# A recurrence's sweeps: gate, norm and feed-back by halves of the tokens, and the skip term from ScalarE

## The chip, the cores and the metric

The kernel runs on the 8 cores of one Trainium2 chip, each core with a batch of its own (512 tokens, 128 features), with no traffic between cores. The metric is the device time of the slowest core in microseconds. TensorE's granted clock is given as a share of 2.4 GHz (0.5 is 1.2 GHz).

## The reference, cut to what matters

Four layers, each `x = x + attn(norm(x)) * silu(ffn(norm(x)))`. The change touches layer 0: its attention is a nonlinear recurrence in which each token's output is fed back into the next token's input, and its ffn is a mixture of eight experts.

```
def step(carry, inp):                     # scanned over the 512 tokens
    state, y_prev = carry
    xBC_t, dt_t, z_t = inp
    xBC = silu(xBC_t + y_prev @ W_rxbc.T)
    dtr = silu(dt_t + y_prev @ W_rdt.T)
    x_t, Bv, Cv = parts of xBC            # 256, 128, 128
    dt = softplus(dtr + dt_bias)
    state = state * exp(dt * A) + dt * x_h * B
    y = (state * C).sum(-1) + D_param * x_h      # the last term is the skip term
    g = y * silu(z_t)
    yn = g * rsqrt(mean(g * g) + EPS) * norm_w
    return (state, yn), yn @ W_out.T
```

## The kernel before, in words

**Sweeps.** `recurrence` (line 574) does not step token by token. It sweeps over all 512 tokens at once with the fed-back y of the sweep before, and does seven sweeps: 0 and 1 in bf16 (`start`, "low"), 2 to 6 in f32. Sweep 0 starts from y = 0. If the last change of y is not small, a loop of further sweeps follows; it is not entered here. Tokens lie along the free dimension, in four chunks of 128 (`CK`).

**One sweep.** TensorE feeds y back (`feed_back`, line 664): for each of four outputs `PRE` (B, C and two halves of x) the weights `w_r`, split into one bf16 part (sweep 1), three (sweeps 2 and 3) or two (4 to 6), times `Yb`, for row half h = 0, then the small dt products, which need both halves, then h = 1. VectorE and ScalarE make dt and `lda` = dt * A; POOL multiplies `upto` by `lda` into `lda_upto` for four chunks (line 809); TensorE sums these (`log_decays`, line 697), and ScalarE's exponentials are the decays within a chunk. ScalarE applies silu to the four outputs, TensorE transposes B and x and multiplies B by C (`Gm`). VectorE makes `dt_end`, `dtx`, `dtxe` (lines 974 to 981). TensorE makes the three chunk states (line 726), VectorE chains them (`state`, `state_decayed`) among the products decay x Gm (`GM`, line 998).

**Behind the states**, which is what the change rewrites, the work is cut by j, the two row halves of the 256 channels, each with all 512 columns in a PSUM bank. TensorE makes the exponents of the decay since the chunk's start (line 738, 64 rows at a time, into banks 2 and 3), ScalarE their exponentials `E` (line 873). `own_chunks(j)` (line 744) writes the skip term as a product with `d_diag`, the diagonal matrix of D_param (line 748), into bank j and adds dtx x GM chunk by chunk (line 754). The past-chunk products S x C go over banks 2 and 3 (line 763). VectorE multiplies by E (line 1014), adds bank j (line 1018), multiplies by `zs` (line 1020); ScalarE squares (line 888); TensorE sums both j in one bank (line 770); ScalarE takes logarithm and exponential (lines 891, 893); VectorE scales to y (line 1025, or 1027) and, in f32 sweeps, subtracts the kept sum `Y` (line 1031; 1034 in the last sweep). POOL adds that difference to `Y` in the next sweep (`keep`, line 797).

**Order.** Each engine's program is written out by hand; waits are semaphore counts (`need`). The mixture's products, 68 of them ("units"), one 128x128x512 f32 product each (first 36 "up", then 32 "down"), are put into TensorE's queue at five places of each sweep by the table `FILL` (line 538): head (behind the feed-back), cross (behind the decays), own (in `own_chunks(0)`, behind the skip products), tail (behind `own_chunks(1)`), after (behind the mean products). ScalarE's `hidden` (line 836), VectorE's `weigh` (line 918) and POOL's `add_expert` (line 803) follow from where units end: `newly_weighable`. POOL also multiplies the picked inputs `xe` in sweep 0 (line 791).

**Setup.** `setup_stage` (line 203) loads weights, norms, projects, and mixes a butterfly matrix in 14 groups of four products: `make_mats` (ScalarE for even groups, POOL for odd), `mix` on TensorE (line 247), `move` on VectorE (line 255). ScalarE also copies `w_r` (line 417), makes the first hidden inputs (line 508) and `zs`. Two products give the rows of a position bias (line 377) behind the last group; ScalarE copies them (line 429), and SyncE stores them (line 286), the stage's last DMA, which it awaits before the stage's barrier.

## Time and profile before

| | us |
|---|---|
| runs of the kernel before: median of 3 (lowest, highest) | 522.45 (520.54, 526.47) |
| the profiled execution | 525.22 |
| its span on the slowest core, core 3 (all cores: 512.4 to 523.1) | 523.1 |
| busy in the span: PE, DVE, ACT, POOL | 442.8, 335.8, 294.0, 184.9 |
| setup, from the span's start to the first operation of sweep 0 | 58.8 |
| the seven sweeps, to the output product | 208.5 |

PE is TensorE's products, PEld its weight loads, DVE is VectorE, ACT ScalarE, POOL GpSimd, SPq the DMA queue of SyncE. One f32 product shows as two records. A line of a window gives its bounds and length, the busy time (instructions) of PE, PEld, DVE, ACT and POOL, TensorE's granted clock, the DMA engines' busy share and their GB/s. A timeline line gives start, duration, engine, source line, operation, out<-in, count, and in brackets the idle time before it and what ended it. A duration over several instructions (x8) is from the first's start to the last's end, drain included. The other three layers and the attention of layer 3, in which the span's chain of waits ends, lie behind the sweeps.

### The profile page before, as it was taken

The page shows a single profiled execution, that of the slowest core. Times are in us where ns is not written, and L with a number is a line of the kernel's source. Part 1 is how long each engine was busy: PE and PEld are TensorE (multiplying, and loading weights), DVE is VectorE, ACT ScalarE, POOL GpSimd, SP SyncE. Part 2 cuts the span into 40 slices and gives each one's busy share as a digit, 9 for nine tenths or more (in the row PEclk, how much of TensorE's full clock was granted, in tenths as well). Part 3 has the DMA queues.
Part 4 walks back from the last instruction along what each step waited for, and adds up shares of the span by engine and source line. Part 5 has one row for each costly group of instructions (what it writes and reads, how often), then busy time and mean ns, then how long its engine had stood idle before and what let it go on. Part 6 is the DMA issues. An engine that isn't in the chain of part 4 may idle for free. (4 is left out here: it accounts for less than half of the span.)

```text
span 523.1 us, 8495 instructions; the slowest of 8 cores (512.4 to 523.1 us)
## 1 busy us (share of the span) xinstructions
PE 442.8 (85%) x2866; PEld 261.2 (50%) x2866; DVE 335.8 (64%) x893; ACT 294.0 (56%) x667; POOL 184.9 (35%) x206
## 2 busy tenths in 40 slices
PE   3869469699999989899983885999998688999994
PEld 2547224235636455455541454436665244777772
DVE  4498295565647585757756563568884254888873
ACT  4247652626334261625243464759996455988882
POOL 3233392303013060604107500345620035888740
PEclk9589677799999999999986987999999978888886
DMA  7951006600000000000004763263400024200000
GB/s 195 261 209 46 6 1 205 171 0 0 1 1 0 3 0 1 0 1 1 1 0 89 195 199 129 80 161 85 83 2 2 0 63 128 53 3 2 2 1 21
DMA packets 15024, 31.38 MB, mean 60 GB/s; under 512 B 4884, under 2 KB 9316, under 8 KB 14180
## 3 DMA queue, kind: packets, MB, share of 16 engines
q1 hardware_dynamic: 14980, 30.82, 21.4%
q8 instruction: 25, 0.41, 0.3%
q14 instruction: 19, 0.16, 0.1%
HBM read 28.84 MB, written 1.97 MB: 59 GB/s over the span
## 5 line engine op out<-in xcount | busy, mean ns | idle before, releaser
L1609 ACT ACTIVATE l_sc<-l_sc,l_nmax 128x512 f32<-128x512 f32 (+3 forms) x128 | 81.2, 637 | 13.7 <-DVE l_nmax L1674 13.3
L1674 DVE CUSTOM_DVE_ANT_0 l_sc<-bank,l_gb 128x512 f32<-128x512 f32 (+3 forms) x128 | 72.2, 585 | 14.5 <-PE bank L1551 13.9
L1558 PE MATMUL bank<-ident,l_sc 128*128 128x128 f32 x416 | 74.1, 298 | 4.7 <-ACT l_sc L1609 3.5
L1558 PEld LDWEIGHTS bank<-ident,l_sc 128*128 128x128 f32 x416 | 54.6, 150 | 24.4 <-ACT l_sc L1609 16.5
L1642 POOL TENSOR_TENSOR l_gb<-l_position_bias,l_gate 128x512 f32<-128x512 f32 x56 | 58.6, 1062 | 15.4 <-DVE l_nmax L1674 15.4
L809 POOL TENSOR_TENSOR l_lda_upto<-l_upto,l_lda 128x512 f32<-128x512 f32 x20 | 20.2, 1039 | 117.2 <-DVE l_lda L954 117.2
L1551 PE MATMUL bank<-k_stack,q_stack 96*128 96x512 bf16 (+3 forms) x128 | 46.0, 370 | 0.3 <-DMA k_stack<-l_parts_dram_k 0.3
L1538 DVE COPY l_PT<-bank 128x512 f32<-128x512 f32 (+3 forms) x64 | 37.5, 587 | 3.8 <-PE bank L1558 3.3
L635 PE MATMUL bank<-l_xe,l_position_bias 128*128 128x512 f32 x64 | 34.2, 668 | 0.5 <-POOL l_xe L791 0.5
L1568 PE MATMUL bank<-l_PT,l_vm 128*32 128x128 f32 x832 | 32.2, 296 | 1.8 <-DVE l_PT L1538 1.8
L888 ACT ACTIVATE l_t<-l_g 128x512 f32<-128x512 f32 (+1 forms) x14 | 8.8, 631 | 43.9 <-DVE l_g L1020 43.9
L1536 ACT ACTIVATE l_PT<-bank 128x512 f32<-128x512 f32 (+3 forms) x64 | 31.9, 499 | 0.0
L643 PE MATMUL bank<-l_position_bias 128*128 128x512 f32 x64 | 29.7, 599 | 0.0
L1452 POOL MEMSET l_vm<- 128x2048 f32 x2 | 3.6, 1810 | 67.3 <-POOLq L43 67.3
L1568 PEld LDWEIGHTS bank<-l_PT,l_vm 128*32 128x32 f32 x832 | 23.1, 117 | 7.7 <-issue 5.3
L669 PE MATMUL bank<-l_Yb,l_w_r 128*128 128x512 bf16 x104 | 24.4, 379 | 0.0
L1609 ACT ACTIVATION_READ_ACCUMULATOR l_sc<-l_sc,l_nmax 128x1 f32 x128 | 24.4, 191 | 0.0
L697 PE MATMUL bank<-l_lda_upto,l_after 128*128 128x512 f32 x40 | 20.3, 627 | 2.3 <-POOL l_lda_upto L809 2.0
L998 DVE TENSOR_TENSOR l_GM<-l_decay,l_Gm 128x512 f32<-128x512 f32 (+1 forms) x28 | 22.2, 794 | 0.0
L1631 POOL TENSOR_TENSOR l_gb<-w_rel,w_slope 128x512 f32<-128x512 f32 x16 | 16.2, 1040 | 13.6 <-DVE l_nmax L1674 13.5
L635 PEld LDWEIGHTS bank<-l_xe,l_position_bias 128*128 128x128 f32 x64 | 12.8, 210 | 14.9 <-issue 13.1
L1027 DVE TENSOR_TENSOR l_g<-l_g,l_rs 128x512 f32<-128x512 f32 x10 | 6.9, 688 | 20.4 <-ACT l_rs L893 20.4
(392 smaller groups left out, 934.8 us busy)
## 6 DMA issues: line engine op xcount, KB each, us to landing
l_position_bias<-l_bias_rows_dram SPq DMA_DIRECT2D x16, 448.0 KB, 6.1
l_position_bias<-in_w SPq DMA_DIRECT2D x2, 2048.0 KB
l_xe<-moe_pick SPq DMA_DIRECT2D x1, 2048.0 KB, 8.7
l_position_bias<-moe_coef SPq DMA_DIRECT2D x1, 2048.0 KB, 9.0
l_share<-l_share_dram SPq DMA_DIRECT2D x4, 512.0 KB, 6.9
q_stack<-l_parts_dram_q SPq DMA_DIRECT2D x2, 864.0 KB
k_stack<-l_parts_dram_k SPq DMA_DIRECT2D x6, 288.0 KB
l_parts_dram_q<-l_parts SPq DMA_DIRECT2D x6, 128.0 KB, 1.7
```

The costliest lines, as they stand in the source:

```text
L635: pe.matmul(bank[:, :], w["w1"][:, e, f * P:(f + 1) * P], w["xe"][:, e, :], start=(e == 0), stop=False)
L643: last = pe.matmul(ps[UP_BANKS[e % 2]][:, :], w["w2"][:, e, f, :], w["h"][:, f, :], start=(f == 0), stop=(f == FT - 1))
L669: last = pe.matmul(ps[n][:, :], w_r[:, part, h, p * P:(p + 1) * P], Yb[:, h, 0:TOK], start=(h == 0 and part == 0), stop=(h == 1 and part = ...
L998: dve.tensor_tensor(GM[:, c, :, :], decay[:, c, :, :], Gm[:, c, :][:, None, :].to_broadcast([P, NHM, P]), ALU.mult).then_inc(s["GM_done"], 1)
L1536: engine.activation(dst, src, ACT.Copy).then_inc(s["act_copied"], 1)
L1538: engine.tensor_copy(dst, src).then_inc(s[copier(n) + "_copied"], 1)
L1551: pe.matmul(ps[SCORE_BANKS[n % NBUF]][:, 0:k], stacks[0][:, g, c, i * P:(i + 1) * P], stacks[1][:, g, c, 0:k], start=True, stop=True).then ...
L1558: last = pe.transpose(ps[TURN_BANKS[n % NTURN]][:, j * P:(j + 1) * P], sc[:, n % RING_TILES, j * P:(j + 1) * P], mem["ident"][:, :])
L1568: last = pe.matmul(ps[OUT_BANK][cols, i * P:(i + 1) * P], vm[:, g, j, cols], PT[:, m % 2, c, j, :], start=False, stop=(g == GROUPS - 1 and ...
L1609: act.activation(sc[:, n % RING_TILES, 0:k], sc[:, n % RING_TILES, 0:k], ACT.Exp, scale=-1.0, bias=nmax[:, n:n + 1], accum_out=rsum[:, i, ...
L1642: pool.tensor_tensor(t["gb"][:, n % n_gate, :], bias(h, i), gate[:, i, h:h + 1].to_broadcast([P, NT]), ALU.mult).then_inc(s["pool_gated"], 1)
L1674: dve.tensor_tensor_reduce(sc[:, n % RING_TILES, 0:k], mem["ps"][SCORE_BANKS[n % NBUF]][:, 0:k], b, 1.0, 3e38, ALU.add, ALU.min, nmax[:, n ...
```

## The change

Behind the states, work is cut by q, the two halves of the tokens (256 columns: chunks 0 and 1, chunks 2 and 3), each with both row halves j side by side in one bank.

- `feed_back(q)` does 256 columns of both h for each output: twice the products, half as wide. dt's products still need both halves.
- `d_diag` is gone. ScalarE copies x scaled by `d_skip` into banks 0 and 1 (four copies of 128x256, behind the decays 2 and 3), and TensorE adds the own-chunk products to it.
- The exponents use full 128-row products with `lda_rep`, a copy of `lda` spread over 64 columns per head, which POOL makes behind `lda_upto`. Half q waits for `dtx` of its own chunks only.
- TensorE's order: own 0, past 0, fill "own", own 1, past 1, fill "tail", mean square 0, fill "after", mean square 1. ScalarE squares half q, waits for its mean, takes logarithm and exponential, then turns to the next half.
- VectorE's order: multiply, add and gate half 0, the same for half 1, then scale half 0, scale half 1.
- `FILL` moves units from "after" and "own" to "head" and "cross"; experts 0 to 6 are weighed in sweeps 3 to 6, and one is left behind the last sweep (before: two).
- Setup: the rows of the bias are made behind the coefficient transposes and behind group 7, ScalarE copies them around `make_mats(8)`; POOL makes all its groups before the bf16 starting weights.

The core of the diff:

```diff
-FILL = {0: dict(cross=1, own=4, tail=3, after=4), 1: dict(head=1, cross=2, own=4, tail=3, after=4), 2: dict(head=1, tail=3, after=6),
-        3: dict(tail=3, after=4), 4: dict(head=1, tail=3, after=4), 5: dict(head=1, tail=3, after=4), 6: dict(head=1, tail=3, after=5)}
+FILL = {0: dict(cross=1, own=4, tail=4, after=3), 1: dict(head=3, cross=2, own=3, tail=4, after=2), 2: dict(head=3, cross=2, own=1, tail=4, after=1),
+        3: dict(head=3, cross=1, own=1, tail=3), 4: dict(head=3, cross=1, own=1, tail=3), 5: dict(head=3, cross=1, own=1, tail=3), 6: dict(head=3, cross=1, tail=3)}
...
                     for n, p in enumerate(PRE):
-                        for part in range(parts):
-                            last = pe.matmul(ps[n][:, :], w_r[:, part, h, p * P:(p + 1) * P], Yb[:, h, 0:TOK],
-                                             start=(h == 0 and part == 0), stop=(h == 1 and part == parts - 1), skip_group_check=True)
+                        for h in range(2):
+                            for part in range(parts):
+                                last = pe.matmul(ps[n][:, HALVES[q]], w_r[:, part, h, p * P:(p + 1) * P], Yb[:, h, HALVES[q]],
+                                                 start=(h == 0 and part == 0), stop=(h == 1 and part == parts - 1), skip_group_check=True)
...
+                need(pe, "rep_done", k, 1)
+                for q in range(2):
+                    need(pe, "dtx_done", k, 2 * q + 2)
+                    for c in range(max(1, 2 * q), 2 * q + 2):
+                        for j in range(2):
+                            heads = slice((c - 1) * NHM + 2 * j, (c - 1) * NHM + 2 * j + 2)
+                            last = pe.matmul(past_bank(q, c, j), m["lda_rep"][:, heads, :].rearrange("p h f -> p (h f)"), m["upto"][:, :], start=True, stop=True)
...
-                        pe.matmul(ps[j][half, :], m["d_diag"][:, j, half], av[:, X_T[j], :], start=True, stop=False, skip_group_check=True)
...
+                def own_chunks(q):
+                    need(pe, "skip_done", k, q + 1)
+                    for c in range(2 * q, 2 * q + 2):
+                        need(pe, "GM_done", k, c + 1)
...
+                def past_chunks(q):
+                    need(pe, "E_done", k, q + 1)
+                    for c in range(max(1, 2 * q), 2 * q + 2):
+                        need(pe, "s_done", k, c)
...
+                def mean_square(q):
+                    need(pe, "sq_done", k, q + 1)
+                    need(pe, "s_done", k, q + 2)
...
                 own_chunks(0)
+                past_chunks(0)
+                fill(k, "own")
                 own_chunks(1)
+                past_chunks(1)
                 fill(k, "tail")
+                mean_square(0)
                 fill(k, "after")
+                mean_square(1)
...
+                pool.tensor_copy(m["lda_rep"][:, :, :], m["lda"][:, NHM:][:, :, None].to_broadcast([P, HN - NHM, HF])).then_inc(s["rep_done"], 1)
...
+                for q in range(2):
+                    need(act, "decay_done", k, 3 + q)
+                    for j in range(2):
+                        last = act.activation(own_bank(q, j), av[:, X_T[j], HALVES[q]], ACT.Copy, scale=m["d_skip"][:, j:j + 1])
+                    last.then_inc(s["skip_done"], 1)
...
+                for q, cols in enumerate(HALVES):
+                    need(act, "g_done", k, q + 1)
+                    act.activation(t1[:, :, cols], g[:, :, cols], ACT.Square).then_inc(s["sq_done"], 1)
+                    filled(k, "after" if q else "tail")
+                    need(act, "ms_mm", k, q + 1)
+                    act.activation(rs[:, cols], ps[4 + q][:, 0:HALF], ACT.Ln, bias=mem["eps"][:, 0:1], scale=1.0 / DI).then_inc(s["ln_done"], 1)
+                    need(act, "ln_done", k, q + 1)
+                    act.activation(rs[:, cols], rs[:, cols], ACT.Exp, scale=-0.5).then_inc(s["rs_done"], 1)
...
+                past_added(0)
+                gated(0)
+                past_added(1)
+                gated(1)
+                fed_back(0)
+                fed_back(1)
```

Setup:

```diff
             make_mats(pool, 5)
-            pool.wait_ge(s["diag"], 2)
+            for g in range(7, GROUPS_OF_BLOCKS, 2):
+                make_mats(pool, g)
             pool.wait_ge(s["ident_loaded"], 16)
             pool.wait_ge(s["set"], 3)
             starting_weights(pool, m, start)
-            for g in range(7, GROUPS_OF_BLOCKS, 2):
-                make_mats(pool, g)
...
             last.then_inc(s["ct_mm"], 1)
+            bias_row(0)
             mix(pe, 6)
...
+            mix(pe, 7)
+            bias_row(1)
+            for g in range(8, GROUPS_OF_BLOCKS):
                 mix(pe, g)
...
+            row_moved(0)
             make_mats(act, 8)
+            row_moved(1)
...
+            dve.tensor_copy(m["d_skip"][:, :], vec[:, 0:2])
             for h in range(2):
-                dve.tensor_scalar(m["d_diag"][:, h, :], mem["ident"][:, :], vec[:, h:h + 1], None, ALU.mult).then_inc(s["diag"], 1)
```

`bias_row(c)` is the bias product of before into bank 0; `row_moved(c)` is ScalarE's copy of it, awaited by the next product.

## Rows read from the trace of the kernel before

**Rows 1.** Windows of sweeps 0, 1, 2 and 5.

```profile
58.78:89.52 30.74, 21.97 (x88) 9.89 (x89) 20.40 (x33) 16.23 (x28) 20.16 (x14) 0.70 0.22 72
89.52:117.73 28.21, 23.22 (x109) 9.99 (x108) 16.12 (x38) 12.29 (x23) 4.03 (x4) 0.88 0.37 97
117.73:149.22 31.49, 31.18 (x170) 16.65 (x169) 17.61 (x41) 13.50 (x25) 4.03 (x4) 1.00 0.00 1
...
208.24:237.32 29.08, 27.66 (x159) 15.32 (x157) 19.75 (x44) 12.02 (x22) 8.63 (x8) 1.00 0.00 1
```

**Rows 2.** Timeline, middle of sweep 5: start, duration, engine, line, out<-in, [idle before].

```profile
210.35 0.19 DVE L937 TENSOR_REDUCE l_dtr<-bank 128x16 f32<-128x32 f32 x1 [1.21 <-PE bank L680]
...
214.33 2.12 PE L697 MATMUL bank<-l_lda_upto,l_after 128*128 128x512 f32 x4 [0.50 <-POOL l_lda_upto L809]
...
217.23 2.13 POOL L797 TENSOR_TENSOR l_Y<-l_Y,l_Yb 128x512 f32<-128x512 f32 x2
...
218.32 1.08 DVE L974 TENSOR_TENSOR l_dt_end<-l_dt,l_small 128x16 f32<-128x16 f32 x1
...
220.18 1.16 PE L726 MATMUL bank<-l_dtxe,l_bT 128*128 128x256 f32 x4
...
221.97 1.53 PE L738 MATMUL bank<-l_upto,l_lda 128*64 128x128 f32 x24 [0.63 <-DVE l_dtx L981]
```

**Rows 3.** Timeline, end of sweep 5, until sweep 6 feeds back.

```profile
226.07 1.60 PE L763 MATMUL bank<-l_act,l_S 128*128 128x128 f32 x12
...
227.61 1.08 PE L748 MATMUL bank<-l_act,l_d_diag 128*64 128x512 f32 x4
...
227.71 1.02 DVE L1014 TENSOR_TENSOR l_E<-bank,l_E 128x384 f32<-128x384 f32 x2 [1.73 <-PE bank L763]
...
228.52 1.04 PE L754 MATMUL bank<-l_GM,l_dtx 128*64 128x128 f32 x16
...
229.49 2.84 PE L643 MATMUL bank<-l_position_bias 128*128 128x512 f32 x6
...
231.41 0.63 ACT L888 ACTIVATE l_t<-l_g 128x512 f32<-128x512 f32 x1 [0.69 <-DVE l_g L1020]
...
232.17 1.88 PE L770 MATMUL bank<-l_t,ones 128*128 128x512 f32 x4
...
233.88 3.60 PE L643 MATMUL bank<-l_position_bias 128*128 128x512 f32 x8
...
235.47 0.69 DVE L1027 TENSOR_TENSOR l_g<-l_g,l_rs 128x512 f32<-128x512 f32 x1 [4.09 <-ACT l_rs L893]
...
237.32 1.89 PE L669 MATMUL bank<-l_Yb,l_w_r 128*128 128x512 bf16 x8
```

**Rows 4.** ScalarE on 256 columns: durations min/median/max in ns, by line.

```profile
L70 ACT ACTIVATE ln_rs<-bank,eps x8: 458/476/476, 7.3 to 415.4; 128x256 f32<-128x256 f32 x8
...
L72 ACT ACTIVATE ln_rs<-ln_rs x8: 417/418/418, 7.8 to 415.9; 128x256 f32<-128x256 f32 x8
```

**Rows 5.** Sweep 1: windows ahead of and at the cross fills; TensorE timeline.

```profile
88.00:98.00 10.00, 6.46 (x41) 2.90 (x39) 5.09 (x15) 5.96 (x12) 4.03 (x4) 0.97 0.93 241
98.00:104.00 6.00, 5.43 (x20) 2.33 (x20) 2.82 (x9) 2.29 (x6) 0.00 (x0) 0.50 0.38 85
...
96.36 0.61 PE L661 MATMUL bank<-l_start_ident,l_act 128*128 128x128 bf16 x8
...
99.44 3.62 PE L635 MATMUL bank<-l_xe,l_position_bias 128*128 128x512 f32 x4
```

**Rows 6.** Timeline, sweep 0, VectorE beside POOL.

```profile
70.63 2.35 DVE L993 TENSOR_TENSOR l_S<-l_S,l_small 128x256 bf16<-128x256 bf16 x1
```

**Rows 7.** Timeline, end of setup: ScalarE and SyncE's DMA issue.

```profile
43.91 1.14 ACT L417 ACTIVATE l_w_r<-l_position_bias 128x512 bf16<-128x512 f32 x2
...
55.47 0.32 SPq L286 DMA_DIRECT2D l_bias_rows_dram<-l_t  x1
```

**Rows 8.** Timeline, behind the last sweep: first expert weighed.

```profile
267.20 0.75 DVE L918 SCALAR_TENSOR_TENSOR ln_sq<-bank,l_b,l_position_bias 128x512 f32<-128x512 f32 x1
```

163 lines of the change are left out of this document (76 added, 87 removed).

## The prediction

> **What bounds the kernel now.** I read the windows by sweep first, because every edit but the setup's lies in the recurrence. It takes 208.5 us of the profiled span of 523.1 us: sweep 0 30.7 us, sweep 1 28.2, sweep 2 31.5, and sweeps 3 to 6 29.1 to 30.0 (sweep 5's row stands for the four) [rows 1]. TensorE is busy 99% of sweep 2 and 95% of sweep 5, at a granted clock of 1.00; in sweeps 0 and 1 it is less busy and the clock is 0.70 and 0.88 [rows 1]. So a sweep is neither a pure chain of waits nor pure throughput: TensorE works through one ordered queue in which the mixture's products ("fills", 0.86 us each: four take 3.60 us with the last drain [rows 3]) stand between the products of the recurrence.
>
> Then I read the timeline of sweep 5. VectorE's first step on the new dt, at 210.35, is my zero; the period is 29.08 us [rows 1, 2]. Its end is a chain with nothing overlapped: past-chunk products from 226.07, VectorE E x bank at 227.71 after 1.73 idle, both adds and gates until 231.4, the second square at 231.41, TensorE's mean products 232.17 to 234.05, logarithm and exponential, VectorE's scaling at 235.47 after 4.09 idle, TensorE's feed-back at 237.32, which one fill too many holds back by 0.4 us [rows 3].
>
> **The change, sweep 5 step by step** (times in us after the zero; before in brackets).
> Feed-back: 16 products of 512 columns become 32 of 256. Eight take 1.89 with a drain of 0.16 (four fills of 0.86 take 3.60), so 0.216 each, which is 512 columns at 2.4 GHz; the weight load is hidden [rows 3]. I take 0.108 for a half, so no cost. From above it could be 0.216 again. Small products with a new load each (eight of 128 columns in 0.61 with the drain [rows 5]) run at about 0.064, so I take the lower end.
> A rule speaks against this step, and I weigh it here. The Trainium skill, "TensorE: Matmul & The Clock Gate", section "The mechanism", says that a weight load overlaps a running product only when the row group differs, and "LDWEIGHTS (loading the stationary operand)" makes a 128-column load about 107 ns. By it a half product would take 0.107 + 0.107 = 0.214, an estimate. Its time for the kernel is rival 3's. The trace disagrees: a 512-column product would then take 0.32, and it takes 0.216.
>
> Head: TensorE is through the second part of the feed-back at +1.55, as before. Three fills instead of one: to +4.13; the two small products, 0.5: +4.65. Before, it waited for POOL's first decay input until +3.98 [rows 2], so of 1.72 us added about 1.05 is hidden. Two decay products +6.4, transposes and BC products as before (2.1) +8.5, two decay products +10.2, one fill "cross" +11.1. The state products start there [before +9.83, rows 2]: 1.25 late.
> POOL: one copy of 128x768 for lda_rep behind the four lda_upto (which end at +6.9). The trace has no such copy; by its 128x512 products of 1.04 it is 1.5, and I take that (ends 0.8 and 3.0). It pushes Y's two sums [217.23, rows 2] and the experts' sums back by 1.5. That matters through VectorE: dt_end, 16 elements, took 1.08 and ended with POOL's sum [rows 2]; in sweep 0 a product of 256 elements took 2.35 [rows 6], where 512 elements take 0.69 [rows 3]. So VectorE's operations that read only SBUF wait while POOL works. The new copy gives dt_end about the same wait (dtx starts at +9.65, before +9.15) and moves the experts' sums onto VectorE's decay x BC products, 0 to 0.9 us.
> VectorE's states then end at +16.2 (before +15.6), or +17.1 blocked.
> Exponent inputs: 24 half-width records in 1.46 become six full products, by the past-chunk row 0.26 each [rows 2, 3]: even. TensorE: exponents +13.5, third state +14.1.
> Skip term: four TensorE products go, 0.91 per pair by start to start (227.61 to 228.52) [rows 3], 1.8 us per exact sweep. ScalarE gets four copies of 128x256 into PSUM; none is in the trace: lower end 0.3 by start to start, upper end 0.63 (the 512-element square), taken 0.42 as the half-width exponential [rows 3, 4]. They run +11.0 to +12.7, where ScalarE waited for the exponents anyway: hidden, 0.8 exposed at worst.
> TensorE goes on: own chunks 0 (0.97 [rows 3]) +15.1, past chunks 0 (two of 0.26) +15.6, one fill +16.5, own 1 +17.4, past 1 (four) +18.45, three fills +21.0, mean products of half 0 (0.86) +21.9.
> VectorE: half 0 needs only chunks 0 and 1: multiply, add, gate from +16.25 to +18.1; half 1 waits for past 1: +18.7 to +20.8 [before, both: +21.03]. ScalarE squares half 0, then stands behind the three fills: Ln and Exp (0.48 + 0.42 [rows 4]) to +23.05, only then squares half 1 (+23.7). TensorE mean 1 to +24.7, Ln and Exp +25.85, VectorE's two operations on half 1 +27.3. Half 0 of the feed-back (1.73) runs meanwhile, +24.7 to +26.4. dt's products wait for half 1: next zero +27.9, against 29.08. Blocked by POOL's sums it is +28.7. So 1.2 or 0.4; I take 0.8 for sweeps 4 and 5 each.
>
> **The other sweeps**, by the same list. Sweep 3 has three-part weights, 0.86 more on TensorE ahead of the head fills, which are then fully exposed: 0.4 saved. Sweep 2: before, six fills "after" held the feed-back until 149.22; now only one is there, but the second half comes late: 1.1 saved. Sweep 1: the clock is 0.50 from 98 to 104, and two cross fills take 3.62 instead of 1.7 [rows 5]; VectorE waits behind them. TensorE was busy 6.46 of the 10 us ahead of it [rows 5]; now two more fills lie there. If the clock holds, cross ends about 2.1 earlier and all in all 5.0 are saved; if it falls all the same, 2.7, mostly from the half order. I take 3.6. Sweep 0 runs at POOL's pace (20.2 us of POOL's work [rows 1]); the copy costs there what the shorter end gives, and four own fills now wait for chunk 1, perhaps at the low clock: -0.5 to 2, taken 0.8. Sweep 6 has no own fill: the last y is 1.5 to 2.1 earlier, and only one expert is left to weigh (before two, the first at 267.20 [rows 8], and a POOL sum behind): 2.1 to 2.95 earlier in the gate, taken 2.4.
>
> **Setup.** Two d_diag scalings leave VectorE (0.2 each); two bias-row products (0.86 by the fills' row) move ahead of butterfly groups 6 and 8 and delay groups behind them by 1.5. The store of the rows at 55.47, whose landing now ends the stage, goes early. But ScalarE, busy from 43.91 [rows 7] without a gap to 52.6, now stops in row_moved(1) until TensorE has done group 7 and the second row (+3.3), copies two rows (1.1), and so ends its last table load at 57.6, where the store landed near 57.4. Cost -1 to +1, taken 0.3 loss. POOL's starting casts move behind its four groups, into idle time. SP's queue loses a wait and is ahead of nothing.
>
> **Sum:** 0.8 + 3.6 + 1.1 + 0.4 + 0.8 + 0.8 + 2.4 - 0.3 = 9.6 us. The profiled execution (525.22, of which 2.1 lies outside the span) becomes 515.6. The runs shown have a median of 522.45, 2.8 below it; the saving carries over, as it is spent in waits and fixed durations: 512.9 us.
>
> **Rivals.**
> 1. *The savings are eaten on other engines.* POOL's copy blocks VectorE in every exact sweep, the clock in sweep 1 falls anyway, the setup loses 1. Then 0 + 2.7 + 1.1 + 0.2 + 0.4 + 0.4 + 2.1 - 1.0 = 5.9, time 516.6. For it: 1.08 and 2.35 above. Against: POOL has under 9 us of work in an exact sweep [rows 1].
> 2. *The halves don't overlap.* dt needs both, ScalarE takes half 1 up only after half 0's exponential, and own and tail fills (0.86 each) stand ahead of both; if VectorE's states end 1 us later still, the end is as late as before, and only sweeps 1 and 2 give anything: about 2.5 saved, 520.
> 3. *Slower: half products cost as much as whole ones.* Place: the feed-back on TensorE. At 0.216, sweeps 2 and 3 (24 + 24 products more each) pay 5.1, sweeps 4 to 6 2.5 (3.5, less 1.0 idle ahead of dt), sweep 1 0.4: 18.1 against 9.6 saved, time 531. It decides from about 0.165 per half product. For it: 32 weight loads in place of 16. Against: the 0.064 of the small products [rows 5].
>
> **How the numbers follow.** Forecast 0.60, rival 1 0.22, rival 2 0.10, rival 3 0.08. A measurement of this kernel tells about 1% (5.2 us) from no change. The forecast's own spread (7 to 14 saved) lies beyond it and half of rival 1 does: faster 0.73; the rest of rival 1 and rival 2: same 0.19; slower 0.08. The range, 507.0 to 519.5, takes in sweep 1 with the clock held and the unblocked sweeps below, and rival 1 and a part of rival 2 above.
>
> **What would show it.** Right: 256-column feed-back products at 0.108; VectorE's first gate at +18 and second at +21 in sweep 5; ScalarE's half-1 square directly behind its exponential; clock 1.00 between 98 and 104; periods near 28.2 in sweeps 4 and 5; ScalarE's last table load, not the store, ahead of sweep 0. Wrong: POOL's copy above 2 us, VectorE products on SBUF above 1 us, exact periods of 29 or more, or a half product above 0.165.

## The result, and the profile after

The changed kernel took 519.73 us (median of ten runs; the kernel before beside it 524.77). The ratio is 0.989, with an interval of 0.984 to 0.993: faster by 1.1%, about 5.9 us. The forecast was 512.9 us, 9.6 us saved; the result lies just above the end of its range. The profiled execution of before was one of the slower ones (layer 3 at a lower clock on two cores, one of them core 3, whose span it was: 106.4 and 106.8 us in place of 97) and that of the changed kernel a fast one (513.72 us, where its ten runs took 514.97 to 533.37), so I compare stages and not spans.

Where the time went, as means over the eight cores, read from start to start of the instructions that open each stage (the sweep by VectorE's first step on the new dt; layer 1 from the second write of the norm before it to that of the norm behind it):

| stage | before | after | saved | forecast |
|---|---|---|---|---|
| setup | 59.40 | 60.66 | -1.3 | -0.3 |
| sweep 0 | 31.96 | 32.68 | -0.7 | 0.8 |
| sweep 1 | 29.96 | 25.62 | 4.3 | 3.6 |
| sweep 2 | 31.49 | 30.76 | 0.7 | 1.1 |
| sweep 3 | 29.08 | 28.26 | 0.8 | 0.4 |
| sweeps 4 and 5, each | 29.06 | 27.39 | 1.7 | 0.8 |
| sweep 6, to the residual sum | 31.55 | 28.86 | 2.7 | 2.4 |
| from there to the norm | 5.15 | 4.50 | 0.6 | 0 |
| layer 1 | 49.02 | 54.35 | -5.3 | 0 |
| layer 2 | 91.43 | 91.51 | -0.1 | 0 |

The seven sweeps gave 11.2 us, more than forecast (9.9). Half of it was lost again in layer 1, of which the change touches no line. Added up, the stages save 5.2 us; without layer 1 it would be 10.5.

The 0.6 us to the norm are clock: TensorE's first four records of the norm (128x256, f32) took 1.8 to 2.1 us on all cores before, and 1.13 on six of the eight after. On the other two, cores 0 and 3, the output product ran at half clock as well (3.78 us for 1.98), and sweep 6 took 29.9 us there in place of 28.5.

The windows of the changed kernel's core 7, its slowest: setup, then sweeps 0, 1, 2 and 5 (columns as in [rows 1]; the bounds here and below lie within 0.3 us of the instructions named).

```profile
0.00:63.59 63.59, 44.57 (x164) 30.06 (x164) 36.29 (x104) 29.12 (x63) 15.66 (x52) 0.87 0.47 147
63.59:96.26 32.67, 22.79 (x94) 10.77 (x95) 21.07 (x33) 18.21 (x34) 20.92 (x15) 0.74 0.24 81
96.26:121.88 25.62, 21.51 (x130) 11.43 (x128) 16.51 (x38) 14.08 (x29) 4.79 (x5) 1.00 0.32 89
121.88:152.63 30.75, 30.08 (x186) 19.41 (x183) 18.00 (x41) 15.97 (x32) 4.80 (x5) 1.00 0.00 1
208.28:235.66 27.38, 25.13 (x163) 16.96 (x161) 19.73 (x43) 13.91 (x28) 9.39 (x9) 1.00 0.01 1
```

Sweep 1 now has a granted clock of 1.00, 0.88 before [rows 1], and TensorE has less to do in sweep 5 (25.13 us for 27.66). The middle and the end of sweep 5 on the same core; its zero, as in [rows 2], is VectorE's L969 at 208.52:

```profile
208.12 0.35 PE L701 MATMUL bank<-l_w_rdt,l_Yb 128*128 128x8 bf16 x8 [0.71 <-DVE l_Yb L1060]
208.34 1.91 PE L690 MATMUL bank<-l_Yb,l_w_r 128*128 128x256 bf16 x16
208.52 0.19 DVE L969 TENSOR_REDUCE l_dtr<-bank 128x16 f32<-128x32 f32 x1 [0.45 <-PE bank L701]
...
215.38 0.82 POOL L838 COPY l_lda_rep<-l_lda 128x768 f32<-128x768 f32 x1
...
216.86 0.42 DVE L1006 TENSOR_TENSOR l_dt_end<-l_dt,l_small 128x16 f32<-128x16 f32 x1
...
219.34 1.66 ACT L902 ACTIVATE bank<-l_act,l_d_skip 128x256 f32<-128x256 f32 x4
219.50 1.03 PE L747 MATMUL bank<-l_dtxe,l_bT 128*128 128x256 f32 x4
...
225.79 0.69 DVE L1045 TENSOR_TENSOR l_g<-l_g,l_zs 128x512 f32<-128x512 f32 x1
...
228.49 0.69 DVE L1045 TENSOR_TENSOR l_g<-l_g,l_zs 128x512 f32<-128x512 f32 x1
...
229.35 1.03 PE L787 MATMUL bank<-l_t,ones 128*128 128x256 f32 x4
...
231.91 1.13 PE L787 MATMUL bank<-l_t,ones 128*128 128x256 f32 x4 [1.53 <-ACT l_t L921]
...
232.88 1.92 PE L690 MATMUL bank<-l_Yb,l_w_r 128*128 128x256 bf16 x16
...
234.03 0.69 DVE L1056 TENSOR_TENSOR l_g<-l_g,l_rs 128x512 f32<-128x512 f32 x1 [1.24 <-ACT l_rs L926]
```

The reader is to see three things. Sixteen half products take 1.91 us, drain of 0.16 included: 0.109 each, half of a whole one (0.216). The first half's feed-back starts at 232.88, ahead of VectorE's scaling of the second half at 234.03: the halves overlap. And ScalarE's four skip copies (1.66 us for all, 0.42 each) end ahead of products that come at 222.2.

Layer 1 on core 4. First the kernel before, then the changed one; each from the norm to TensorE's first product, then 12 us and 12 us more.

```profile
275.88:283.50 7.62, 0.00 (x0) 0.00 (x0) 3.40 (x12) 2.53 (x4) 5.13 (x4) 0.65 0.21 55
283.50:295.50 12.00, 11.37 (x40) 6.02 (x40) 8.71 (x21) 4.10 (x11) 11.62 (x7) 0.80 0.70 173
295.50:307.50 12.00, 9.02 (x32) 4.70 (x32) 7.20 (x22) 6.58 (x15) 0.00 (x0) 1.00 0.81 213
```

```profile
263.03:268.03 5.00, 0.00 (x0) 0.00 (x0) 0.89 (x4) 1.36 (x4) 2.50 (x3) 0.60 0.00 0
268.03:280.03 12.00, 9.52 (x25) 4.25 (x25) 9.56 (x23) 4.04 (x8) 12.00 (x7) 0.64 0.73 231
280.03:292.03 12.00, 10.58 (x28) 6.61 (x28) 4.62 (x12) 2.71 (x7) 2.26 (x2) 0.53 0.72 233
```

Before, TensorE starts late and is then busy 11.37 of 12 us, with 40 records; the clock is 0.80 and then 1.00. After, it starts 2.9 us earlier, is busy 9.52 of 12 us with 25 records, and the clock is 0.64 and then 0.53. Three rows of each timeline say why. Before:

```profile
283.82 2.07 PE L1170 MATMUL bank<-xa,w_cn_w 128*128 128x256 f32 x4 [8.69 <-issue]
...
289.24 0.66 PE L1208 MATMUL bank<-ident,w_l_wd 128*128 128x128 f32 x4
...
291.73 1.12 PE L1214 MATMUL bank<-xa,w_l_wk 128*128 128x512 f32 x2
```

After:

```profile
268.06 2.08 PE L1215 MATMUL bank<-xa,w_cn_w 128*128 128x256 f32 x4 [6.04 <-issue]
...
276.41 0.66 PE L1253 MATMUL bank<-ident,w_l_wd 128*128 128x128 f32 x4 [2.46 <-DVE w_l_wd L200]
...
279.93 2.07 PE L1259 MATMUL bank<-xa,w_l_wk 128*128 128x512 f32 x2
```

The four transposes of layer 1 wait for VectorE's `across` step. Now that TensorE starts early, it stands there for 2.46 us (2.5 to 3.8 on the eight cores); before, VectorE was done when it came, within 0.2 us. The transposes themselves come as early in both kernels, 13.1 us behind the norm on core 4. So the wait as such makes the stage no longer than before. What is longer lies behind it: the wk product, for one, takes 2.07 us in place of 1.12. In the mean of the cores 28 us of layer 1 run at the lower clock in place of 18, and 10 us more at half speed cost about 5 us of work, as much as the stage is longer by (5.3).

The late start of before was not made by a wait in the program: at the branch behind the recurrence (L159), TensorE's sequencer took 3331 ns, and 358 ns in the changed kernel. That row of both:

```profile
L159 PEldq COMPARE_BRANCH  x1: 3331/3331/3331, 280.4 to 280.4; - x1
```

```profile
L159 PEldq COMPARE_BRANCH  x1: 358/358/358, 267.6 to 267.6; - x1
```

The first product comes 7.7 to 9.1 us behind the norm on the eight cores before, and 4.7 to 4.8 after.

### The profile page after: what moved, and what is told of

Read it like the earlier page. It is cut to its first block and busy times, and to the rows that moved or that the text cites. A ratio compares the mean times of both kernels' runs of the same rounds, so it can differ in the third digit from the quotient of the medians.

```text
span 511.7 us, 8612 instructions; the slowest of 8 cores (505.1 to 511.7 us)
## 1 busy us (share of the span) xinstructions
PE 427.3 (84%) x2874; PEld 266.8 (52%) x2874; DVE 336.6 (66%) x892; ACT 306.0 (60%) x709; POOL 188.9 (37%) x212
## 3 DMA queue, kind: packets, MB, share of 16 engines
q1 hardware_dynamic: 14980, 30.82, 20.8%
## 5 line engine op out<-in xcount | busy, mean ns | idle before, releaser
L1603 PE MATMUL bank<-ident,l_sc 128*128 128x128 f32 x416 | 69.9, 282 | 5.2 <-ACT l_sc L1654 3.9
L1603 PEld LDWEIGHTS bank<-ident,l_sc 128*128 128x128 f32 x416 | 48.6, 142 | 26.0 <-ACT l_sc L1654 22.1
L1596 PE MATMUL bank<-k_stack,q_stack 96*128 96x512 bf16 (+3 forms) x128 | 43.3, 348 | 0.4 <-DMA k_stack<-l_parts_dram_k 0.4
L1613 PE MATMUL bank<-l_PT,l_vm 128*32 128x128 f32 x832 | 29.6, 278 | 1.8 <-DVE l_PT L1583 1.8
L236 POOL TENSOR_TENSOR l_GM<-l_act,l_coef 128x128 f32<-128x128 f32 x28 | 12.1, 449 | 37.5 <-PE bank L247 29.7
L690 PE MATMUL bank<-l_Yb,l_w_r 128*128 128x256 bf16 x208 | 24.7, 273 | 0.0
L1613 PEld LDWEIGHTS bank<-l_PT,l_vm 128*32 128x32 f32 x832 | 20.9, 110 | 7.2 <-ACT l_PT L1581 4.0
L1030 DVE TENSOR_TENSOR l_GM<-l_decay,l_Gm 128x512 f32<-128x512 f32 (+1 forms) x28 | 23.5, 839 | 0.0
L690 PEld LDWEIGHTS bank<-l_Yb,l_w_r 128*128 128x128 bf16 x208 | 19.6, 98 | 3.1 <-DVE l_Yb L1060 0.8
L924 ACT ACTIVATE l_rs<-bank,eps 128x256 f32<-128x256 f32 x14 | 6.6, 473 | 24.0 <-PE bank L787 24.0
```

Of the source, the lines that this page charges most:

```text
L690: last = pe.matmul(ps[n][:, HALVES[q]], w_r[:, part, h, p * P:(p + 1) * P], Yb[:, h, HALVES[q]], start=(h == 0 and part == 0), stop=(h == ...
L1030: dve.tensor_tensor(GM[:, c, :, :], decay[:, c, :, :], Gm[:, c, :][:, None, :].to_broadcast([P, NHM, P]), ALU.mult).then_inc(s["GM_done"], 1)
L1596: pe.matmul(ps[SCORE_BANKS[n % NBUF]][:, 0:k], stacks[0][:, g, c, i * P:(i + 1) * P], stacks[1][:, g, c, 0:k], start=True, stop=True).then ...
L1603: last = pe.transpose(ps[TURN_BANKS[n % NTURN]][:, j * P:(j + 1) * P], sc[:, n % RING_TILES, j * P:(j + 1) * P], mem["ident"][:, :])
L1613: last = pe.matmul(ps[OUT_BANK][cols, i * P:(i + 1) * P], vm[:, g, j, cols], PT[:, m % 2, c, j, :], start=False, stop=(g == GROUPS - 1 and ...
```

## The experiments

Each kernel's stages as means over its eight cores; the ratio stands where the comparison gave one. "+r" has e3's edit too. "Low clock in it" is the time of layer 1 at the lower clock. The runs of before beside them had medians of 525.62 (e1 to e4), 526.31 (e5 to e8), 520.99 (e9 to e12) and 525.15 (e13 to e15), so ratios compare across these groups and times do not.

| run | recurrence | layer 1 | low clock in it | setup | median us | ratio to before |
|---|---|---|---|---|---|---|
| before | 212.2 | 49.0 | 18 | 59.4 | 524.77 | |
| after | 201.0 | 54.4 | 28 | 60.7 | 519.73 | 0.989 |
| e1 late start | 201.2 | 50.5 | 22 | 61.8 | 518.57 | |
| e2 products ahead | 200.6 | 55.7 | 28 | 60.0 | 518.63 | 0.983 (0.972 to 0.994) |
| e3 reorder | 200.3 | 48.5 | 19 | 59.7 | 511.07 | |
| e4 both | 200.9 | 48.4 | 15 | 60.8 | 515.47 | |
| e10 busy gap | 200.9 | 50.1 | 19 | 60.6 | 511.62 | 0.980 (0.976 to 0.985) |
| e9 before + reorder | 212.2 | 50.0 | 18 | 60.1 | 522.89 | 1.003 (1.001 to 1.005) |
| e5 rows back +r | 201.3 | 47.1 | 16 | 59.1 | 512.52 | 0.978 (0.970 to 0.986) |
| e6 whole feed-back +r (stages: cores 0 to 3) | 218.2 | 46.4 | 14 | 60.9 | 548.76 (524.02 to 553.46) | |
| e7 old exponents +r | 203.3 | 51.4 | 21 | 61.0 | 516.58 | 0.985 (0.975 to 0.996) |
| e8 old fills +r | 208.9 | 48.5 | 19 | 60.4 | 522.08 | |
| e13 skip on TensorE +r | 212.8 | 51.6 | 21 | 60.3 | 524.03 | 1.002 (0.997 to 1.007) |
| e15 before + new fills | 221.0 | 50.3 | 18 | 59.8 | 530.76 | 1.015 (1.006 to 1.024) |
| e12 both mends (the kernel of e5) | 200.7 | 48.0 | 18 | 59.4 | 507.45 | 0.973 (0.970 to 0.976) |
| e14 e12, bf16 exponents old | 202.5 | 47.1 | 15 | 59.4 | 506.96 | 0.971 (0.964 to 0.979) |

**Layer 1.** My theory (A) was that the clock there follows how dense TensorE's work is; the rivals, that the waits simply add (B), or that it is chance (C).

```diff
             all_loaded(pe)
+            pe.wait_ge(s["scaled_across"], FT3)
             layer(0, 0)
```

> The changed kernel with one wait more: TensorE holds its first product of layer 1 until VectorE's four scalings of the across step have run, 3.4 us later (8.2 us behind the layer norm in place of 4.75, as before the change). Theory A (the clock in layer 1 follows how dense TensorE's work is when it starts, and the early, sparse start leaves it at the lower level): layer 1 falls from 54.4 us (mean of the cores, 51.9 to 57.1) to 50 or less although it starts later, and the time at the lower clock within it from 28 to some 19 us. Rival B (the order of work within layer 1 has nothing to do with it, and the wait simply adds): 54.4 plus up to 3.4, 55 to 58 us, lower clock 28 us or more. Rival C (only the phase, by chance): 50 to 57 us with a spread of several us between cores.

Layer 1 fell to 50.5 us, just outside the theory's 50, though its first product came 8.4 us behind the norm. A wait that makes a stage 3.9 us shorter: rival B falls. At the transposes TensorE now waits 0.14 us at most. The spread between cores stayed wide (49.1 to 53.2), so this run alone leaves rival C.

```diff
                 pe.transpose(ps[1][0:1, 0:P], ...).then_inc(s["worst_mm"], 1)
+                for n in range(10):
+                    pe.matmul(ps[6][:, :], sweeps[0]["ident"][:, :], sweeps[0]["w_r"][:, 0, 0, :], start=True, stop=True)
```

> The changed kernel with ten further bf16 products (128x512, results unused) on TensorE behind the last product of the recurrence, in the 6.0 us in which it has nothing to do before layer 1. They add work and take none out. Theory A (the clock in layer 1 comes from the idle time before it): first products of layer 1 at the full clock (four 128x256 ones in about 1.1 us in place of 2.1), layer 1 at 47 to 50 us, the whole at 515 us or less. Rival B (the gap of 2.46 us within layer 1, where TensorE waits for VectorE's across step, is what keeps the clock low): 52 us or more, no change beyond 1%.

No gain: 55.7 us. On core 4 the added products ran at full clock and ended at 263.5. Then 3.85 us of idle time followed, layer 1's first products took 2.08 us as without them, and the 12 us from 280.03, behind the gap at the transposes, which is still there (3.85 us too on this core), ran at 0.50:

```profile
261.38 2.10 PE L813 MATMUL bank<-l_w_r,l_start_ident 128*128 128x512 bf16 x9
267.33 2.08 PE L1218 MATMUL bank<-xa,w_cn_w 128*128 128x256 f32 x4 [3.85 <-issue]
```

```profile
280.03:292.03 12.00, 10.58 (x27) 6.52 (x26) 4.40 (x11) 2.72 (x7) 1.57 (x1) 0.50 0.81 190
```

So theory A in this form (the idle time ahead of layer 1 sets its clock) is wrong, and its rival, the gap at the transposes, stands.

```diff
-            pe.wait_ge(s["across"], 2 * FT3)
-            for b in range(FT3):
-                last = pe.transpose(ps[v_bank][...], f["up_inner"][:, b, 0:P], mem["ident"][:, :])
-            last.then_inc(s["up_turned"], 1)
             twisted(0)
 ...
             pe.matmul(ps[k_bank][:, :], wk[:, :], xn[:, :], ...).then_inc(s["k_mm"], 1)
+            pe.wait_ge(s["across"], 2 * FT3)
+            ...
```

> The changed kernel with one move: in layer 1 the four transposes that wait for VectorE's across step stand behind the wk product instead of before the first twist product, so the wait of 2.46 us on TensorE goes. Theory A: part of the return, layer 1 at 50 to 53 us, as TensorE's work gets denser though it starts as early; if the gap alone is the cause, 49 or less. Rival (the clock does not follow the gap): 2.4 us less by the wait alone, some 52 us, and the same 28 us at the lower clock.

Layer 1 at 48.5 us, 5.9 less. The wait at the transposes is 0.4 us in the mean of the cores, 3.2 in the changed kernel, so the wait itself can be 2.8 of it at most. On core 4, norm to first product, and the two windows of 12 us behind:

```profile
262.51:267.25 4.74, 0.00 (x0) 0.00 (x0) 0.90 (x4) 1.21 (x3) 2.28 (x3) 0.61 0.00 0
267.25:279.25 12.00, 10.59 (x40) 5.78 (x40) 11.03 (x26) 4.94 (x11) 12.00 (x7) 0.87 0.70 157
279.25:291.25 12.00, 9.33 (x28) 4.73 (x26) 6.07 (x17) 5.13 (x11) 2.48 (x2) 0.86 0.77 188
```

With the same early start, 40 records run in the first 12 us instead of 25, and the clock is 0.87 instead of 0.64. Nor is it chance (C of e1): the seven profiles with this order and the early start (e3, e4, e5, e6 on cores 0 to 3, e8, e12, e14) lie at 46.4 to 48.5, the two without it (after, e2) at 54.4 and 55.7. The gap was the cause; e10 below takes its parts apart.

> Both of the two last edits: ten unused products ahead of layer 1 and the transposes behind the wk product. Theory A: TensorE at the full clock from layer 1's first product on, layer 1 at 45 to 48 us, the whole some 6 to 9 us below the changed kernel. Rival (the clock in layer 1 is not set by the work ahead): 51 us or more.

48.4 us: the added products bring nothing beside the move, and the forecast of 45 to 48 was wrong on the same ground as e2's.

```diff
+            for h in range(2):
+                pe.matmul(ps[TWIST_BANK][:, 0:HALF], mem["ident"][:, :], xn[:, HALVES[h]], start=True, stop=True)
             pe.wait_ge(s["across"], 2 * FT3)
```

> The changed kernel with TensorE's gap in layer 1 filled instead of moved: two fp32 products of 128x256 (results unused) stand before the transposes that wait for the across step. The wait itself is as long. If the clock is what the gap costs: layer 1 at 50 to 52 us (54.4 less the clock's share, which is the 5.9 us that the move gave less the 2.4 of the wait), lower clock some 20 us in place of 28. If the wait in the queue is the cost and the clock follows something else: 54 us or more, 28 us at the lower clock.

50.1 us, 19 us of them at the lower clock. The transposes come no earlier for it, TensorE does work whose result is unused, and the stage is 4.3 us shorter: this share is the clock alone. The other 1.6 us of e3 come at the same 19 us of lower clock; I take them for the wait, in which e3 has work of use.

```profile
273.03 1.29 PE L1252 MATMUL bank<-xa,ident 128*128 128x256 f32 x4
275.59 0.66 PE L1255 MATMUL bank<-ident,w_l_wd 128*128 128x128 f32 x4 [1.27 <-DVE w_l_wd L200]
```

> The kernel before the change with the reordered layer 1 alone (the transposes that wait for VectorE's across step behind the wk product). Theory (layer 1 lost its time because the changed kernel enters it 3 us earlier and so meets the gap, which the 3.3 us branch ahead of it had hidden before): TensorE meets no gap there now, so layer 1 stays at 48 to 49.5 us (49.0 as it was), 520 to 525 in all. Rival (the order of layer 1's products is better by itself, whenever it starts): 46.5 us or less, some 3 us below before.

In the kernel before the move gives nothing (layer 1 at 50.0, a little above the forecast; five cores lie at 48.9 to 49.3 and three at 51.5 to 51.8). The rival falls: it is not a better order as such, it mends what the earlier start laid open.

One program shows both starts at once. In e15 (the kernel before with other fills, layer 1 as before) the branch L159 takes 3.7 to 4.4 us on cores 0 to 2 and 0.45 to 0.46 on cores 3 to 7. The first three meet no wait at the transposes and take 48.4 to 48.9 us for layer 1; the other five wait 2.7 to 3.4 us and take 50.0 to 54.8. Branch and transposes on core 0, then on core 4:

```profile
L159 PEldq COMPARE_BRANCH  x1: 3711/3711/3711, 289.0 to 289.0; - x1
```

```profile
297.76 0.66 PE L1208 MATMUL bank<-ident,w_l_wd 128*128 128x128 f32 x4
```

```profile
L159 PEldq COMPARE_BRANCH  x1: 456/456/456, 286.6 to 286.6; - x1
```

```profile
295.41 1.12 PE L1208 MATMUL bank<-ident,w_l_wd 128*128 128x128 f32 x4 [3.35 <-DVE w_l_wd L200]
```

**Setup.** On cores 0, 3, 5 and 7 of the changed kernel it took 61.7 to 63.6 us, on the others 58.1 to 58.9. On core 7, TensorE and ScalarE around the two row products:

```profile
42.63 1.89 PE L334 MATMUL bank<-l_E,l_rel_embed 40*16 40x512 f32 x2
...
44.44 2.09 PE L247 MATMUL bank<-l_g,l_GM 128*128 128x129 f32 x8
...
49.87 1.89 PE L334 MATMUL bank<-l_E,l_rel_embed 40*16 40x512 f32 x2
...
51.80 0.59 ACT L393 ACTIVATE l_t<-bank 16x512 f32<-16x512 f32 x1 [5.49 <-PE bank L334]
...
60.99 1.28 ACT L438 ACT_TABLE_LOAD   x1
```

```profile
42.60:52.00 9.40, 9.40 (x30) 5.77 (x30) 2.96 (x9) 2.54 (x7) 1.59 (x4) 0.50 0.02 4
```

The clock was 0.50 from 42.6 to 52.0, where TensorE never paused. A row product costs 1.89 there and a group 2.09 (1.40 at 59.03 with the clock high), and ScalarE waits 5.49 us for the second row. The edit of e5 puts back what the diff moved:

```diff
-            bias_row(0)
             mix(pe, 6)
 ...
-            mix(pe, 7)
-            bias_row(1)
-            for g in range(8, GROUPS_OF_BLOCKS):
+            for g in range(7, GROUPS_OF_BLOCKS):
                 mix(pe, g)
+            for c in range(2):
+                pe.matmul(ps[c][0:NH, :], rel_embed[:, :], onehot[:, c * 512:(c + 1) * 512], ...)
```

> The kernel of the reordered layer 1 with the setup's two bias rows back where they stood before the change: TensorE's row products behind its last group of butterfly products, ScalarE's row copies behind the z gates. All else of the setup stays as changed. If the bias rows in the middle of the groups are what makes the setup run long on some cores (TensorE held at bias row 0, then groups 6 to 8 at the lower clock): no core's setup at 62 to 64 us; but ScalarE's last table load ends the stage 1 to 3 us later than in the short case, so the mean stays at 59 to 60.5 us (60.0 in the mean of the four changed kernels looked at). Rival (the long setups come from when the inputs' transfers land, not from the rows): one to three cores of eight at 62 to 64 us still, and the mean 1 to 3 us up.

No core above 60.4 us, mean 59.1. In the three profiles with this edit (e5, e12, e14) the 24 setups lie between 56.8 and 60.5 us; in each of the eleven others with the rows among the groups (after, e1 to e4, e6 to e8, e10, e11, e13) the longest is 63.5 to 64.2. The lower clock comes with this edit too (15 us of the setup in the mean of e5), but the row products and ScalarE's wait no longer lie in it. The rival, the landing of the inputs, falls. As the slowest core sets the time, the longest setup is what should count; what this edit alone gives to the kernel's time no ratio shows.

**The recurrence.**

```diff
-                def feed_back(q):
+                def feed_back():
 ...
                         for h in range(2):
                             for part in range(parts):
-                                last = pe.matmul(ps[n][:, HALVES[q]], ..., Yb[:, h, HALVES[q]], ...)
+                                last = pe.matmul(ps[n][:, :], ..., Yb[:, h, 0:TOK], ...)
 ...
-                    feed_back(0)
 ...              (the wait for half 1, and dt's products)
-                    feed_back(1)
+                    feed_back()
```

> The kernel of the reordered layer 1 with TensorE's feed-back products whole again (8 per sweep of 128x512, all behind the second half's feed-back and the dt products; before the change 4 of them lay ahead of it). Forecast's account (half products at 0.108 are hidden in the wait for the second half, and the dt chain, not the four pre-activations, is what the sweep goes on from): 0 to 0.9 us per sweep more, 0.3 at the likeliest; sweeps 3 to 6 at 27.4 to 28.3. If the halves were worth more than that: 28.5 or more.

Missed by far. I read cores 0 to 3 alone, as the other four ran at a lower clock still from sweep 4 on (34.0 to 38.8 us a sweep). On cores 0 to 2 sweeps 3 to 5 take 30.8 to 32.3 us, and the recurrence takes 18 us more than e3's; only sweep 1 got shorter (24.9 us for 25.6). Core 0, the end of sweep 4, with the clock of the window behind 217 below it:

```profile
216.75 0.36 PE L697 MATMUL bank<-l_w_rdt,l_Yb 128*128 128x8 bf16 x8 [2.47 <-DVE l_Yb L1056]
216.96 4.87 PE L688 MATMUL bank<-l_Yb,l_w_r 128*128 128x512 bf16 x14
```

```profile
217.00:220.40 3.40, 3.40 (x15) 1.27 (x12) 1.95 (x9) 1.80 (x5) 0.38 (x1) 0.59 0.00 0
```

Without the first half's products TensorE idles 2.47 us ahead of dt (0.71 in the changed kernel), the clock falls to 0.59 behind it, and its sixteen products (the trace has records of fourteen), 3.6 us at 0.216 each with the drain, take 4.87. So in this order the half products do not only take 1.7 us off the path; they keep the clock. It is not the order of before either: there half of the whole products lay ahead of dt's, and an exact sweep took 29.06 us.

```diff
-                            pe.matmul(past_bank(q, c, j), m["lda_rep"][...], m["upto"][:, :], ...)
+                            for i in range(2):
+                                head = c * NHM + 2 * j + i
+                                pe.matmul(past_bank(q, c, j)[HF * i:HF * (i + 1), :], lda[:, head:head + 1].to_broadcast([P, HF]), m["upto"][:, :], ...)
```

> The kernel of the reordered layer 1 with the exponents of the past chunks as before the change: two products of 64 stationary columns read by broadcast from lda for each (chunk, j) in place of one of 128 from the copy lda_rep; POOL's copy goes. In the exact sweeps these are 6 more fp32 products of 128x128 per sweep, each two passes: 6 x 0.2 to 0.3 = 1.2 to 1.8 us of TensorE's time ahead of chunk_state(2) and the own products. If TensorE sets the pace there (my account): sweeps 4 and 5 at 28.2 to 29.0 in place of 27.39. If VectorE does (its chain of states and gates): under 27.8.

27.70 in sweeps 4 and 5, 0.3 more: less than my account had, and inside the other one's 27.8, with VectorE's chain setting the pace. Sweep 0 got 0.5 us shorter than e3's, as POOL's copy was gone, but on cores 0 and 7 sweep 1 took 30.5 and 28.8, and sweep 6 took 1.2 us more in the mean. The kernel's time holds something else too: the branch L159 took 3.5 to 5.5 us in this build, layer 1 started 7.9 to 9.9 us behind the norm and took 51.4 us, 3 more than e3's.

> The kernel of the reordered layer 1 with the expert products placed as before the change (tail=3, after=4 in most sweeps; head 1, cross 0). My account (products behind the mean squares lie ahead of the next feed-back only where TensorE waits anyway, those at the head cover the wait for lda): within 0.5 us per sweep, 27.0 to 27.9 in sweeps 4 and 5, sweep 1 and 2 within 1 us. If the new placing is what gave the 0.9 us per sweep that I had not forecast: 28.1 to 28.4 in sweeps 4 and 5. And TensorE has five products left behind the last mean square: if these hold the clock up for layer 1, that stage falls below 48.5 us.

28.17 in sweeps 4 and 5, 0.8 more. Sweep 1 took 30.2 (25.6), sweep 6 32.6 (28.5); sweeps 2 and 3 are 1.1 and 0.8 shorter with one fill less in each. The whole is 8.6 us, so the account (within 0.5 us per sweep, 1 in sweeps 1 and 2) missed, most of all in sweeps 1 and 6. The rival's 28.1 to 28.4 holds for sweeps 4 and 5. Sweep 1 on core 7:

```profile
92.38:123.35 30.97, 26.07 (x130) 13.05 (x128) 16.49 (x38) 14.06 (x29) 4.79 (x5) 0.83 0.33 90
```

The same products as in the changed kernel (x130) take 26.07 us at 0.83 in place of 21.51 at 1.00.

> The kernel before with the changed placing of the experts' products alone; no halves, skip term and exponents as they were. If placing alone carries what its undoing cost (8.6 us, of which 4.6 in sweep 1 and 4.1 in the last sweep): sweep 1 near 26 us in place of 29.96, the last stretch near 29, and the recurrence at 203 to 206. If it pays only with the halves (three products ahead of lda's small products delay a sweep that has no second half to wait for): the exact sweeps at 29.5 to 31, and the recurrence at 209 to 214.

Neither: sweep 1 did gain (26.8 in the mean), but sweeps 2 to 5 rose to 35.2, 31.7, 32.6 and 31.0, and the kernel is 1.5% slower than before. The placing alone is a loss. That three fills ahead of the small products pay only where the halves give the time back is how I read it; no run varies the head fills alone.

The first kernel with the skip term on TensorE (e11) opened all four parts of a bank (two column ranges, two row halves) before it added the own-chunk products:

> The kernel of the reordered layer 1 with the skip term back on TensorE: eight products of 64 stationary columns by 256 per sweep ahead of the own-chunk products, ScalarE's four copies gone, d_diag scaled in the setup again. If TensorE sets the pace at that place (forecast: 1.8 us per exact sweep): sweeps 4 and 5 at 28.8 to 29.3 in place of 27.39. If VectorE's chain does, and the halves alone bring the gain: under 28.0.

It does not compute the recurrence rightly. On two of its cores the sweeps did not settle, so the loop behind the branch ran too, and the run took 22,078 us. Its sweeps 4 and 5 took 29.11. The next opens each pair of heads right ahead of its own products:

```diff
-                    need(pe, "skip_done", k, q + 1)
+                    for j in range(2):
+                        for i in range(2):
+                            half = slice(HF * i, HF * (i + 1))
+                            pe.matmul(own_bank(q, j)[half, :], m["d_diag"][:, j, half], av[:, X_T[j], HALVES[q]], start=True, stop=False, ...)
```

> The kernel of the reordered layer 1 with the skip term on TensorE again, by column half and pair of heads: two products of 64 stationary columns by 256, then the eight own-chunk products of that pair. ScalarE's four copies are gone, d_diag is scaled in the setup again. If TensorE sets the pace there: 29.1 in sweeps 4 and 5 in place of 27.39, so 1.7 per exact sweep. If the halves alone bring the gain: under 28.0.

29.11 in sweeps 4 and 5, 1.72 us per exact sweep: the forecast's 1.8. Besides, five cores lost the clock in sweep 1 (30.56). Its layer 1, too, starts late behind a branch of 3.8 to 4.9 us and takes 51.6 us.

**The versions that beat both kernels.**

> The changed kernel with both mends, the transposes of layer 1 behind the wk product and the setup's bias rows behind the last group (the same kernel as in the run of the rows, timed in five rounds). If both losses are what they were read as: 6 us from layer 1 and 1 to 3 from the longest setups off the changed kernel, 509 to 513 us, faster than the kernel before by 2 to 3%. If the other runs were lucky phases of the clock: 514 to 520.

507.45 us (506.96 to 507.81), 2.7% below before, where the changed kernel lies 1.1% below it. It is e5's kernel, and the two ratios agree (0.973 and 0.978).

> Both mends, and in sweeps 0 and 1 (bf16) the exponents by broadcast from lda as before the change, without POOL's copy, which stands ahead of the experts' inputs on POOL; exact sweeps as changed. If the copy is what made sweep 0 longer than before (32.7 against 32.0, where the forecast had a gain of 0.8): sweep 0 at 31.8 to 32.0 and the whole 0.5 to 1 us below both mends alone (507.45). Rival (what sweep 0 gains, sweep 1 gives back, as VectorE and TensorE have to wait for other things, or the clock falls): sweep 1 at 26.5 or more, 507 to 510 in all.

506.96 us (505.34 to 510.95), the same within what the runs tell apart. Sweep 0 fell to 31.9 from 32.7, as theory had it, but on three cores (0, 2 and 5) sweep 1 took 28.8 to 30.5. The rival holds as well. And on six cores the output product ran at half clock, with sweep 6 at 29.9 us, as on cores 0 and 3 of the changed kernel; in e12 it was one core. Sweep 1 on core 2, and on core 4:

```profile
90.79:121.33 30.54, 26.17 (x135) 13.01 (x134) 16.39 (x38) 14.16 (x29) 4.03 (x4) 0.83 0.40 102
```

```profile
91.00:116.62 25.62, 21.24 (x135) 11.38 (x134) 16.40 (x38) 14.08 (x29) 4.03 (x4) 1.00 0.35 93
```

One program, the same 135 records, and 4.9 us between two cores by the granted clock alone.

## Why the prediction was wrong

**The step that failed** is the last one of the sum: "the saving carries over, as it is spent in waits and fixed durations". It took every stage behind the sweeps as fixed. Layer 1 was not: it lost 5.3 us. What the runs showed in its place: TensorE starts layer 1 2.9 to 4.4 us earlier, meets a wait of 2.5 to 3.8 us at the transposes, which come no earlier for it, and the gap keeps the clock low behind it (e10: 4.3 us back by filling it with unused work; e3: 5.9 by moving real work into it). Neither term was in any rival. The row from which it could have been suspected was there to read, the 8.69 us before TensorE's first product of layer 1, which I took as part of the stage and did not ask after.

Of the 6.8 us between forecast and result, 2.3 are the base: the forecast starts from 522.45, and before took 524.77 beside the changed kernel. The other 4.5 are savings that did not come, 9.6 forecast and 5.0 between the medians. Layer 1 is more than all of them; the other stages together saved 0.9 more than forecast.

**Setup** was mis-sized: 0.3 forecast, 1.3 in the mean, and more on the slowest core. I had seen ScalarE's wait for the second row (3.3 us; 5.49 on core 7) and that its table load, not the store, would end the stage, which it did. What I left out is that TensorE's groups there run at half clock on some cores (0.50 from 42.6 to 52.0 on core 7).

**Sweep 0** had the wrong sign: forecast 0.8 saved, 0.7 lost. POOL's copy (0.82 us) stands ahead of the experts' inputs at POOL's pace; with it gone (e14) the sweep is 31.9. I had named that cost and then set it off against a shorter end that did not come.

**Sweep 1** went by the case in which the clock holds, on all eight cores: 4.3 saved, where I had 5.0 for that case, 2.7 for the other, and took 3.6.

**Sweeps 4 and 5** kept to the unblocked working. State products at +10.98 (forecast +11.1), first gate done at +17.96 (+18.1), second at +20.66 (+20.8), mean products of half 0 done at +21.86 (+21.9), the next zero at +27.38 (+27.9). The mis-sized term is POOL's blocking: I had averaged 1.2 us with a blocked case of 0.4, since dt_end had ended with POOL's work at 1.08 us [rows 2]. It now took 0.42, and the copy 0.82, not 1.5. The saving was 1.7, more than either case. Sweeps 2 and 3 were off by 0.4 each, in opposite directions.

**The parts.** The skip term was priced right in the exact sweeps 4 and 5 (1.72 for 1.8, e13). The exponents cost little either way (0.3, e7). What I had not seen is that the parts need each other: undone one by one they cost 3.0 (exponents), 8.6 (fills), 12.5 (skip term) and 18 us (half products of the feed-back, in e6's order) of the recurrence, far more together than the 11.2 us that all of them gave, and the fills alone make before 8.8 us slower in the recurrence. Part of that is the clock: sweep 1 at 0.83 in e8 (4.6 us), at 30.56 us on five cores in e13, the feed-back at 0.59 in e6. The cut of gate and norm into halves was not undone by itself in any run.

**The rivals.** The third is refuted: 0.109 per half product, where it decided from 0.165, and sixteen loads and sixteen products of the same 128 rows in 1.91 us. By the rule that stood beside it, in the Trainium skill, "TensorE: Matmul & The Clock Gate", section "The mechanism", a weight load overlaps running products "only when row_grp differs" (another group of rows of the array); the same section also names "the background weight buffer" as a target for which a load is pulled ahead. By the first alone a half product would take 0.214, an estimate, and with it the trace disagrees. The second is refuted by the feed-back at 232.88 ahead of the other half's scaling at 234.03. The first had the right total (5.9 us saved, as measured by the ratio) by luck, with the wrong mechanism: it ate savings inside the sweeps, and sweeps 3 to 6 saved more than forecast. In sweep 5, dt_end's 0.42 for the usual 0.17 to 0.19 of such an operation is what may be POOL's blocking.

**Left open.** Why the branch took 3331 ns before and 358 ns after was not tried. It does not go with the change: e7 and e13, built on the changed kernel, pay 3.5 to 5.5 us again, and in e15 three cores pay it and five do not. So no run shows that an edit of the sweeps made the early start, and with it the loss in layer 1. At which clock a core enters a stage was not controlled in any run; e12's layer 1 still has cores at 46.0 and at 50.0.

## What to carry to other kernels

When a change makes a stage shorter, walk on into the next stage and ask which wait its engines reach earlier than before; a wait that was covered by chance is laid open, and on TensorE it can cost the clock as well. Price a gap on TensorE by the clock of the work behind it, not by its length, and try first to move real work into it. Undo the parts of a compound change one at a time before crediting any: here one part alone was a loss of 1.5%, and together they were a gain. And with eight cores the longest one counts: look at an edit's longest core as well as its mean (the setup's rows back: 1 us in the mean, 3 us and more in the longest). Before reading a kernel's time as the price of one edit, look whether another stage moved with it, as layer 1 did in e7 and e13.

## What the runs showed of the hardware

The same branch cost TensorE's sequencer 0.36 to 5.5 us, depending on the build, and within one program 0.45 us on five cores and 3.7 to 4.4 on three (e15); the other engines took 45 to 67 ns there. A wait of 2.5 to 3.8 us on TensorE went with 10 us more of lower clock in the stage; two unused products in it gave that back (e10), while ten that ended 3.85 us before the stage's first work left it at the lower clock (e2). Two cores with the same instructions differed by 4.9 us in a sweep of 25.6, with granted clocks of 0.83 and 1.00 (e14). A broadcast copy of 128x768 on POOL took 0.82 us, less than its product of 128x512 (1.04); four writes of ScalarE of 128x256 into PSUM took 1.66.
